# Four graph layers on one core: sums over destinations as products with equality matrices

## The chip, the cores and the metric

The kernel runs on one core of one Trainium2 chip. The metric is device time in microseconds, of which three runs and one profiled execution are given. A core has TensorE (matrix products, results in PSUM), VectorE, ScalarE (activations, copies), GpSimd (here it issues the indirect DMAs, which gather or scatter one row per partition) and SyncE (SP, here it issues all other DMAs). In the profile they are PE (PEld: its weight loads), DVE, ACT, POOL and SP.

## The reference

50,000 nodes with 128 features, 25,000 edges, sorted by destination. Four graph layers follow one another, each with a residual and a normalization:

```python
x = layernorm(x + L0(x, edge_attr_64, ...))   # msg: sigmoid(z)*leaky(z), z = [x[src], x[dst], attr] @ W.T + b, summed by dst
x = layernorm(x + L1(x, ...))                 # gat: one-head attention; here each edge's sum goes to its SOURCE node
x = layernorm(x + L2(x, ...))                 # sage: mean of x[src] by dst, twice (h = relu(mean@Wl + b + x@Wr))
x = layernorm(x + L3(x, ...))                 # att: four heads, softmax over the edges of one dst, silu, projection
```

In L1 the row read as destination is the edge's source and the other way round, so scores and sums of that layer go over equal sources. All is fp32.

## The kernel before

**Layout.** Partition p holds the 200 consecutive edges 200p to 200p+199 (125 partitions in use), so an edge's neighbour in the sorted order is the next column of the same partition. A step takes J = 4 columns: 4 tiles of 128 edges, one from each partition; 50 steps make a stage. Node stages take 8 tiles of 128 nodes a step, 49 steps. The rows of new node features live twice in a table in memory: one row per edge slot (valid at the last edge of each destination) and one per node (valid for nodes without edges in).

**Sums by destination.** `running_sum` (L1393 to L1402) lets VectorE run along the columns: acc[j] = acc[j-1] * keep[j] + row[j], where keep is 0 at a new destination; four dependent instructions a step, the first on the step before. The value at a destination's last slot is its sum; sums are dumped to memory each step (L445), since a destination that starts in one partition and ends in the next is mended after the loop: `carry` (one product with `sum_carry`), `fix_gather` and `fix_scatter` (L662 to L674), then a 51st step with the single tile FIX. In gat and att1, `spread_row` (L1461) runs backwards to hand the finished row of a destination to all of its edges.

**Where a source's row lies.** `mark_and_look_up` (L616 to L637): a map of 50,000 integers in memory is filled, 200 indirect DMAs write a slot number at each destination's node (`map_index`), then 200 look up the source of each edge into `table_index`. The first stage with edges comes after that in GpSimd's program.

**Stages.** All engines run the same list in order: nodes1 (normalization of all nodes, zeroing of the sums of gat; no gathers), msg, gat, x2 with nodes2 (dense part of both sage products), sage1 with nodes3, sage2, att1 with nodes4, the maximum of the scores (one block of instructions for all edges), att2. nodes1 has no GpSimd work and runs while the map is made. Each stage waits for what the one before has stored. In gat, sums over equal sources within a step come from products with a matrix of equal keys (TensorE transposes the broadcast keys first; the weights are split into three bf16 parts), then four indirect DMAs add rows to `gat_sums` in memory, one step after the other.

**Order.** Each engine has a software pipeline: `pipeline(engine, n, [(lag, stage, count)...])` runs, in step s, each listed stage for step s - lag, in the order of the list; that order is the engine's instruction order. Nearly all buffers are doubled (index g.b). `wait_done` waits for the same step of a producer, `wait_free` for the step two before (a doubled buffer), `wait_previous` for the step before (a single buffer), `wait_landed` and `wait_drained` for DMAs. For msg the lists are: TensorE `(1, messages), (0, transpose_ends)`; ScalarE `(3, new_x1), (1, sigmoid), (0, copy_ends), (2, x1_root)`; VectorE `(3, x1_shifts), (1, message_sums), (1, x1_sums)`. A square root on ScalarE and a Sigmoid or Silu on it use different activation tables, and the table is loaded at each switch.

## Time and profile before

| | us |
|---|---|
| median of 3 runs | 3879.22 (3862.81 to 3879.45) |
| profiled execution | 3868.1 |
| its span, first to last instruction | 3866.2 |

Busy share of the span: PE 48%, DVE 58%, ACT 57%, POOL 60%; mean granted TensorE clock 0.782 of full speed. DMA moved 657.88 MB, a mean of 170 GB/s. These shares are averages over ten stages with different limits, so they say little; the page's 40 slices and the stretches below are read stage by stage. The stages start at about: map and nodes1 14, msg 542, gat 1103, x2 and nodes2 1760, sage1 2313, sage2 2692, att1 3025, maximum 3420, att2 3430 us.

### The profile page before, as it was taken

The numbers are of one execution on the slowest core, as the hardware profiler recorded it, in microseconds if no ns is written. First come the engines' busy times: TensorE is split into PE (matmuls) and PEld (weight loads), VectorE is DVE, ScalarE is ACT, GpSimd is POOL, SyncE is SP. The second block draws the span as 40 slices with busy tenths as digits, with TensorE's granted clock in tenths as the row PEclk, the third lists the DMA queues.
The fourth block names the chain that finished last, engine by engine and source line by source line (L and its number), as shares of the span: only waits on it lengthen the run. The fifth ranks groups of instructions, "written<-read, shape, count | busy, mean of one in ns | idle before, by whom it ended". The sixth has DMA issues, their size and how long they took to land. (4 is left out here: it accounts for less than half of the span.)

```text
span 3866.2 us, 52555 instructions
## 1 busy us (share of the span) xinstructions
PE 1867.1 (48%) x9114; PEld 1415.7 (37%) x9114; DVE 2233.1 (58%) x8247; ACT 2191.4 (57%) x5081; POOL 2310.7 (60%) x2243
## 2 busy tenths in 40 slices
PE   0000026656654545454777755444677466534442
PEld 0000025556533333332554533222565455523332
DVE  4331004444466666665788845664777577778884
ACT  4551016666654434345787846775444566649996
POOL 7767777777758888874333324554665555515554
PEclk9999997676766776777899978998888777755555
DMA  6882013333333333336999957886676577734442
GB/s 202 271 266 85 0 28 109 110 111 111 111 82 64 60 61 62 61 53 221 324 341 345 350 199 256 300 302 216 210 222 220 177 238 234 229 120 131 131 131 65
DMA packets 330618, 657.88 MB, mean 170 GB/s; under 512 B 68391, under 2 KB 127590, under 8 KB 330554
## 3 DMA queue, kind: packets, MB, share of 16 engines
q1 hardware_dynamic: 237178, 541.08, 41.3%
q0 software_dynamic: 93376, 116.19, 13.8%
q14 instruction: 54, 0.44, 0.0%
q8 instruction: 10, 0.16, 0.0%
HBM read 334.08 MB, written 327.16 MB: 171 GB/s over the span
## 5 line engine op out<-in xcount | busy, mean ns | idle before, releaser
L1069 ACT ACTIVATE node_out<-node_in,n_shift,n_root 128x128 f32<-128x128 f32 (+1 forms) x1568 | 622.9, 482 | 25.2 <-DVE n_shift L1380 25.2
L653 POOL DMA_INDIRECT src_rows<-x_table,table_index x400 | 407.3, 1018 | 380.3 <-DVE acc L1402 116.7
L803 PE MATMUL ps<-ident,src_rows 128*128 128x128 f32 x400 | 91.7, 373 | 679.2 <-DMA own_rows<-in_x_dram,dst_safe_i 668.0
L1081 ACT ACTIVATE t_a<-ps 128x512 f32<-128x512 f32 (+1 forms) x202 | 118.7, 588 | 515.2 <-PE ps L803 515.2
L1357 DVE BATCH_NORM_STATS2 n_stats<-node_in 128x6 f32<-128x256 f32 (+1 forms) x784 | 279.3, 419 | 221.9 <-DMA node_in<-in_x_dram 167.1
L653 POOL DMA_INDIRECT sums<-gat_sums,dst_safe_i x200 | 189.0, 945 | 303.1 <-DVE pre L1573 237.5
L713 POOL DMA_INDIRECT gat_sums<-sums,add_idx x200 | 327.6, 1638 | 68.0 <-issue 59.7
L767 POOL DMA_INDIRECT out_dram<-new_rows,out_index x200 | 198.6, 993 | 247.7 <-ACT new_rows L1069 193.5
L803 PEld LDWEIGHTS ps<-ident,src_rows 128*128 128x128 f32 x400 | 66.2, 193 | 690.5 <-issue 627.2
L1069 ACT ACTIVATE new_rows<-pre,e_shift,e_root 128x128 f32<-128x128 f32 x602 | 247.3, 484 | 74.1 <-DMA x_table<-new_rows 50.8
L1424 DVE TENSOR_TENSOR msg<-ps,gate 128x512 f32<-128x512 f32 x50 | 34.6, 692 | 438.1 <-ACT gate L1095 438.1
L803 PE MATMUL ps<-ident,msg 128*128 128x128 f32 x602 | 119.7, 331 | 319.1 <-DVE msg L1619 160.5
L653 POOL DMA_INDIRECT src_rows<-h_table,table_index x200 | 191.1, 955 | 103.8 <-issue 58.3
L653 POOL DMA_INDIRECT src_rows<-in_x_dram,src_i x200 | 205.0, 1025 | 68.4 <-issue 67.8
L625 POOL DMA_INDIRECT node_map<-slot_i,map_index x200 | 194.7, 974 | 76.7 <-issue 59.9
L653 POOL DMA_INDIRECT own_rows<-x_table,table_index x200 | 195.5, 977 | 65.5 <-issue 55.2
L653 POOL DMA_INDIRECT own_rows<-in_x_dram,dst_safe_i x200 | 188.7, 944 | 72.5 <-issue 57.0
L637 POOL DMA_INDIRECT table_index<-node_map,src_i x200 | 188.8, 944 | 69.7 <-issue 52.5
L803 PEld LDWEIGHTS ps<-ident,msg 128*128 128x128 f32 x602 | 78.9, 166 | 386.6 <-issue 176.5
L1402 DVE SCALAR_TENSOR_TENSOR acc<-acc,keep,src_rows 128x129 f32<-128x129 f32 x400 | 141.4, 353 | 127.3 <-DMA src_rows<-h_table,table_index 73.7
L1081 ACT ACTIVATE t_b<-ps 128x512 f32<-128x512 f32 (+1 forms) x202 | 119.0, 589 | 145.9 <-PE ps L803 145.7
L866 PE MATMUL ps<-node_y,msg 128*128 128x512 f32 (+1 forms) x200 | 110.4, 726 | 158.4 <-DVE node_y L1503 158.4
(280 smaller groups left out, 6449.8 us busy)
## 6 DMA issues: line engine op xcount, KB each, us to landing
own_rows<-x_table SPq DMA_DIRECT2D x300, 256.0 KB, 3.1
x_table<-node_out SPq DMA_DIRECT2D x144, 512.0 KB
acc_dump<-acc SPq DMA_DIRECT2D x200, 264.0 KB
node_in<-x_table SPq DMA_DIRECT2D x96, 512.0 KB
x_table<-new_rows SPq DMA_DIRECT2D x150, 256.0 KB
gat_sums<-zeros SPq DMA_DIRECT2D x49, 528.0 KB, 6.6
node_sums<-gat_sums SPq DMA_DIRECT2D x48, 528.0 KB
node_in<-in_x_dram SPq DMA_DIRECT2D x48, 512.0 KB
```

Of the source, the lines that this page charges most:

```text
L625: g_.indirect_dma_start(out=node_map[:, :], out_offset=bass.IndirectOffsetOnAxis(ap=at_tile(map_index, g, j), axis=0), in_=at_tile(slot_i, ...
L637: g_.indirect_dma_start(out=at_tile(table_index, g, j), out_offset=None, in_=node_map[:, :], in_offset=bass.IndirectOffsetOnAxis(ap=at_til ...
L653: g_.indirect_dma_start(out=to[:, g.b, j, 0:width], out_offset=None, in_=tab, in_offset=bass.IndirectOffsetOnAxis(ap=indices(j), axis=0)). ...
L713: g_.indirect_dma_start(out=gat_sums[:, :], out_offset=bass.IndirectOffsetOnAxis(ap=add_idx[:, g.b, j:j + 1], axis=0), in_=sums[:, g.b, j, ...
L767: g_.indirect_dma_start(out=out[:, :], out_offset=bass.IndirectOffsetOnAxis(ap=at_tile(out_index, g, j), axis=0), in_=new_rows[:, g.b, j, ...
L803: last = te.transpose(ps[bank][g.b][:, j * F:(j + 1) * F], rows[:, g.b, j, 0:F], ident[:, :])
L866: te.matmul(ps[2][g.b][:, 0:n], msg[:, g.b, j, 0:F], same[g.b][:, j, 0:n], start=j == J - 1, stop=j == 0)
L1069: last = sc.activation(to[0:pn, g.b, j, :], rows[0:pn, g.b, j, 0:F], ACT.Identity, bias=NORM[k][2][0:pn, g.b, j:j + 1], scale=NORM[k][1][0 ...
L1081: sc.activation(to[:, g.b, 0:jn * F], ps[bank][g.b][:, 0:jn * F], ACT.Copy).then_inc(L[copied].sem, 1)
L1357: last = v.bn_stats(NORM[k][0][0:pn, g.b, j:j + 2, :].rearrange("p j c -> p (j c)"), rows[0:pn, g.b, j:j + 2, 0:F].rearrange("p j f -> p f ...
L1402: v.scalar_tensor_tensor(acc[:, g.b, j, 0:width], before, keep[:, bass.ds(g.index() * J + j, 1)], rows[:, g.b, j, 0:width], ALU.mult, ALU. ...
L1424: v.tensor_tensor(msg[:, g.b, :, 0:F], ps[3][g.b][:, :].rearrange("p (j f) -> p j f", f=F), gate[:, g.b, :, :], ALU.mult)\
```

## The change

**Layout.** A tile is now 128 consecutive edges, one per partition; 196 tiles (the last one not full), 49 steps of 512 consecutive edges. Edge and node stages have the same number of steps.

**Sums.** `build_pairs` (VectorE, in msg) compares the destination of each partition's edge with a broadcast line of the tile's 128 destinations: a 128x128 matrix of equality for each tile. It is stored to memory (`same_dst`) and read again in gat and att2 (and, times one over the count, as `mean_dst`, in the two sage stages; in att1 again `same_dst`). `rows_from_pairs` multiplies it with the 128 rows, which gives each edge the sum of its destination within the tile; `columns_from_pairs` gives the same transposed. What comes from other tiles is added by `end_sums`, `copy_of_ends` and `rows_from_links` or `columns_from_links`: the sums of the last (going back: first) destination of each of the 4 tiles and of the step before, 5 rows, times precomputed link matrices of 5 rows, loaded per step. The running sums, the spreads, the dumps, `carry`, the mends and the step FIX are gone. The sum waits in PSUM for VectorE or ScalarE, in one buffer (two banks) instead of two.

**Source rows.** The node map is gone. In msg, TensorE and VectorE find for each edge's source its place in the sorted destinations: `past_blocks` marks the blocks of 200 destinations that begin at or below it, `probe` turns the marks into the values of one block (8 bf16 products of 201 columns a step), `gaps_of` (ScalarE) and `count_past` (VectorE, with an accumulator) count within it. After msg some 25 instructions turn the count into the row number `row_i` for all edges. The key line of gat is then stored and broadcast by DMA instead of by ScalarE and a transpose.

**Other parts.** nodes1 runs inside msg's loop, step by step. In msg the inverse root is a power on GpSimd (`inverse_roots`), Sigmoid and a product become Silu, and the bias is one bf16 product. In gat the weights' sums are 10 fp32 products of one column instead of 10 bf16 ones of three. `gat_sums` has rows by slot too, and x2 reads them with direct DMAs instead of gathers. Scores and attention weights go through memory once, because the maximum over a destination is still taken with consecutive edges along a partition. Before msg, destinations are transposed, written to memory, and read back in three forms to build the link matrices.

**Lists of the engines after.** gat: TensorE `(0, spread_ends), (2, gat_project), (0, spread_links), (1, gat_tile_sums)`; ScalarE `(2, gat_copy_projected), (1, gat_copy_sums), (0, exp_scores), (0, weighted_rows)`; VectorE `(0, inverse_column), (0, cut_ends), (0, copy_of_ends), (2, add_indices), (0, inverse_rows), (0, edge_scores), (0, add_scores), (1, same_sources), (0, leaky_scores), (1, keys_apart), (0, clip_scores), (1, keys_of_first), (0, build_means)`. sage1, TensorE: `(0, ends and pairs), (2, sage_h1_rows), (0, own rows and links), (1, sage_h1)`. att2: TensorE `(0, attended_ends), (4, att_project), (0, attended_links), (3, att_back_transpose)`; VectorE `(0, cut_ends), (0, weighted_queries), (6, shifts a), (0, copy_of_ends), (2, shifts e), (4, x4_sums), (4, x4_moments), (0, attended)`. ScalarE's list in msg: `(0, gaps_of(0)), (0, copy_ends), (0, copy_ea), (0, gaps_of(1)), (1, new_nodes), (0, silu_messages), (2, new_x1)`.

```diff
-            def mark_and_look_up():
...
-                def mark(g):
-                    wait_drained(pool, L["marked"], g)
...
-                    for j in range(J):
-                        g_.indirect_dma_start(
-                            out=node_map[:, :], out_offset=bass.IndirectOffsetOnAxis(ap=at_tile(map_index, g, j), axis=0),
-                            in_=at_tile(slot_i, g, j), in_offset=None,
-                            bounds_check=N_NODES - 1, oob_is_err=False).then_inc(L["marked"].sems[g.b], 16)
...
-                def look_up(g):
...
+            def inverse_roots(i):
...
+                lo, hi = 0 if i >= 1 else J, J + DJ if i < DENSE_STEPS else J
+                if i < DENSE_STEPS:
+                    wait_done(pool, D["n_ve"], Step(i // 2, i % 2))
+                if i >= 1:
+                    wait_done(pool, L["e_ve"], Step((i - 1) // 2, (i - 1) % 2))
+                at = both_root[:, i % 2, lo:hi]
+                g_.tensor_tensor(at, at, neg_half[:, lo:hi], ALU.pow).then_inc(rt, 1)
...
+            def end_sums(L, g, rows, bank, width):
...
+                wait_previous(pe, L["ucp"], g)
+                wait_done(pe, L["ucut"], g)
+                wait_landed(pe, L["r_in"], g)
+                for j in range(J):
+                    last = te.matmul(bank[0:K5, 0:width], cuts[:, g.b, j * K5:(j + 1) * K5], rows[:, g.b, j, 0:width],
+                                     start=j == 0, stop=j == J - 1 and g.first())
+                if not g.first():
+                    last = te.matmul(bank[0:K5, 0:width], link_in[:, g.b, GROUP:R_W], ends[:, 1 - g.b, 0:width], start=False, stop=True)
+                last.then_inc(L["aggu"].sem, 1)
...
+            def rows_from_pairs(g, mats, rows, bank, width):
+                for j in range(J):
+                    te.matmul(tile_of(bank, j, width), mats[:, g.b, j, :], rows[:, g.b, j, 0:width], start=j % 2 == 0, stop=False)
+            def rows_from_links(g, bank, width, done):
+                for j in range(J):
+                    last = te.matmul(tile_of(bank, j, width), link_in[:, g.b, j * P:(j + 1) * P], ends[:, g.b, 0:width], start=False, stop=j % 2 == 1)
+                last.then_inc(done.sem, 1)
...
+            def columns_from_pairs(g, mats, rows, bank):
+                for j in range(J):
+                    te.matmul(bank[:, j * P:(j + 1) * P], rows[:, g.b, j, 0:F], mats[:, g.b, j, :], start=j == 0, stop=False)
+            def columns_from_links(L, g, bank, done):
+                wait_done(pe, L["ucp"], g)
+                te.matmul(bank[:, :], ends[:, g.b, 0:F], link_in[:, g.b, 0:GROUP], start=False, stop=True).then_inc(done.sem, 1)
...
+            def probe(h):
+                def make(g):
+                    wait_done(pe, L["probe"], g)
+                    wait_part(pe, L["dact"], g, h)
+                    for i in range(2):
+                        out_c, t = slice(i * (BLOCK + 1), (i + 1) * (BLOCK + 1)), 2 * h + i
+                        lhs = past[0:BLOCKS, g.b, t * P:(t + 1) * P]
+                        te.matmul(ps[1][:, 1, out_c], lhs, rise_hi[:, :], start=True, stop=False)
+                        last = te.matmul(ps[1][:, 1, out_c], lhs, rise_lo[:, :], start=False, stop=True)
+                    last.then_inc(L["dpe"].sem, 1)
+                return make
...
+            def message_ends(g):
+                wait_done(pe, L["msgd"], g)
+                end_sums(L, g, msg, ps[1][:, 0, 2 * P:], CNT_W)
+                wait_previous(pe, L["pre"], g)
+                rows_from_pairs(g, pairs, msg, ps[3], CNT_W)
...
+            pipeline(pe, DENSE_FULL, edges((1, message_ends), (0, probe(0)), (1, message_links), (0, transpose_ends), (0, transpose_ea),
+                                           (0, probe(1)), (0, messages)))
...
+            def cut_ends(L, mats, at):
+                def make(g):
+                    wait_landed(dve, L["s_in"], g)
+                    wait_free(dve, L["aggu"], g)
+                    v.tensor_copy(on_diagonal(g), mats[:, g.b, :, at]).then_inc(L["ucut"].sem, 1)
+                return make
...
+            def copy_of_ends(L, bank, width):
+                def make(g):
+                    wait_done(dve, L["aggu"], g)
+                    v.tensor_copy(ends[:, g.b, 0:width], bank[0:K5, 0:width]).then_inc(L["ucp"].sem, 1)
+                return make
...
+            def build_pairs(g):
+                wait_landed(dve, L["line_in"], g)
+                wait_drained(dve, L["s_out"], g)
+                wait_free(dve, L["agg"], g)
+                for j in range(J):
+                    last = v.tensor_scalar(pairs[:, g.b, j, :], line[:, g.b, j * P:(j + 1) * P], one_of(dcol, g, j), None, ALU.is_equal)
+                last.then_inc(L["sbuilt"].sem, 1)
...
+            def past_blocks(g):
+                wait_landed(dve, L["srow_in"], g)
+                wait_free(dve, L["dpe"], g)
+                v.tensor_scalar(past[0:BLOCKS, g.b, :], src_row[0:BLOCKS, g.b, :], block_from[:, :], None, ALU.is_ge).then_inc(L["probe"].sem, 1)
+            def count_past(g):
+                wait_done(dve, L["dact"], g)
+                for j in range(J):
+                    last = v.tensor_scalar(gaps[:, g.b, j, 0:BLOCK], gaps[:, g.b, j, 0:BLOCK], 1.0, None, ALU.min, ALU.add, hit4[:, g.b, j:j + 1])
...
+            pipeline(dve, DENSE_FULL, edges((0, past_blocks), (1, copy_of_ends(L, ps[1][:, 0, 2 * P:], CNT_W)), (0, build_pairs), (0, cut_pairs),
+                                            (1, x1_sums), (2, x1_shifts)) + [nodes(1, node1_shifts), nodes(0, node1_moments)]
+                     + edges((1, count_past), (0, leaky_messages)))
```

## Rows read from the trace of the kernel before

**Rows 1.** Windows (us): busy PE, PEld, DVE, ACT, POOL; granted clock, DMA share, GB/s

```profile
287.00:545.00 258.00, 0.00 (x0) 0.00 (x0) 10.22 (x38) 20.35 (x54) 191.16 (x203) 1.00 0.12 35
550.00:1075.00 525.00, 332.82 (x1764) 298.81 (x1764) 236.08 (x621) 323.12 (x526) 387.64 (x394) 0.72 0.36 108
1075.00:1103.00 28.00, 10.46 (x44) 9.15 (x44) 12.33 (x38) 15.07 (x30) 3.83 (x4) 0.56 0.23 79
1110.00:1750.00 640.00, 320.86 (x1496) 210.46 (x1496) 413.06 (x2245) 261.99 (x797) 511.79 (x391) 0.71 0.39 60
1760.00:2291.00 531.00, 375.38 (x1862) 254.06 (x1862) 399.76 (x1580) 400.52 (x985) 189.02 (x200) 0.87 0.88 316
2313.00:2665.00 352.00, 183.93 (x776) 101.39 (x776) 213.71 (x768) 255.88 (x624) 178.88 (x188) 0.95 0.86 288
2692.00:2990.00 298.00, 202.29 (x1208) 170.00 (x1208) 206.25 (x773) 132.83 (x330) 191.06 (x200) 0.83 0.69 214
3030.00:3415.00 385.00, 227.30 (x1156) 211.04 (x1157) 273.00 (x677) 252.08 (x624) 206.23 (x190) 0.72 0.69 227
3460.00:3840.00 380.00, 172.59 (x648) 131.01 (x648) 302.48 (x957) 343.13 (x640) 197.25 (x199) 0.54 0.40 122
```

**Rows 2.** Instructions on the node map, and first gathers (ns min/median/max, starts in us)

```profile
L625 POOL DMA_INDIRECT node_map<-slot_i,map_index x200: 969/972/1107, 13.8 to 280.2; - x100
L637 POOL DMA_INDIRECT table_index<-node_map,src_i x200: 938/944/1000, 287.2 to 538.8; - x100
...
L653 POOL DMA_INDIRECT src_rows<-in_x_dram,src_i x200: 939/945/1463, 542.1 to 1067.6; - x100
```

**Rows 3.** GpSimd's timeline in msg and gat (start us, us, what, idle before)

```profile
802.90 0.94 POOL L653 DMA_INDIRECT own_rows<-in_x_dram,dst_safe_i  x1 [0.30 <-issue]
...
1401.65 1.56 POOL L713 DMA_INDIRECT gat_sums<-sums,add_idx  x1 [0.30 <-issue]
```

**Rows 4.** TensorE's timeline in msg, gat, nodes2, sage1 and att2

```profile
800.10 0.39 PE L843 MATMUL ps<-w0d_t,t_b 128*128 128x128 f32 x2
800.32 0.39 PE L844 MATMUL ps<-w0e_t,t_e 65*128 65x128 f32 x2
...
1398.97 4.05 PE L866 MATMUL ps<-node_y,msg 128*128 128x512 f32 x8 [7.32 <-DVE node_y L1503]
1402.85 0.41 PE L873 MATMUL ps<-w_parts,same_bf 128*128 128x3 bf16 x10
...
2100.51 1.98 PE L908 MATMUL ps<-node_x2t,w1r_t 128*128 128x512 f32 x4 [0.73 <-ACT node_x2t L1159]
...
2505.70 0.65 PE L803 MATMUL ps<-ident,msg 128*128 128x128 f32 x4 [1.85 <-DVE msg L1619]
2506.19 0.60 PE L803 MATMUL ps<-ident,own_rows 128*128 128x128 f32 x4
...
3600.76 2.08 PE L1035 MATMUL ps<-outw_sb,t_a 128*128 128x128 f32 x8
```

**Rows 5.** VectorE's timeline in msg, gat and sage1

```profile
807.06 0.69 DVE L1424 TENSOR_TENSOR msg<-ps,gate 128x512 f32<-128x512 f32 x1 [4.25 <-ACT gate L1095]
...
1400.65 0.28 DVE L1475 CUSTOM_DVE_ANT_0 junk<-own_rows,vdst_bc 128x128 f32<-128x128 f32 x1
...
1400.86 0.28 DVE L1475 CUSTOM_DVE_ANT_0 junk<-own_rows,vdst_bc 128x128 f32<-128x128 f32 x1
...
1409.25 1.92 DVE L1503 TENSOR_SCALAR node_h<-ps,key 128x128 f32<-128x128 f32 x4
...
2504.69 0.87 DVE L1619 TENSOR_SCALAR msg<-acc,edge 128x128 f32<-128x128 f32 x4
```

**Rows 6.** ScalarE's timeline in gat, sage1 and att2

```profile
1407.40 1.27 ACT L1125 ACTIVATE msg<-acc,edge 128x128 f32<-128x128 f32 x4
...
2504.55 3.18 ACT L1069 ACTIVATE node_out<-node_in,n_shift,n_root 128x128 f32<-128x128 f32 x8
...
3605.48 1.28 ACT L1249 ACT_TABLE_LOAD   x1
```

More of the change, by code:

```diff
@@ L100, in wait_part @@
 def wait_part(eng, signal, g, part):
-    eng.wait_ge(signal.sem, signal.per * g.index() + (signal.base + part))
+    if not (g.first() and signal.base + part == 0):
+        eng.wait_ge(signal.sem, signal.per * g.index() + (signal.base + part))
 def wait_free(eng, signal, g):
@@ L114, in wait_previous @@
 def wait_previous(eng, signal, g):
-    if not (isinstance(g.k, int) and g.index() == 0 and signal.base == 0):
+    if not (g.first() and signal.base == 0):
         eng.wait_ge(signal.sem, signal.per * g.index() + signal.base)
@@ L406, in gnn_program @@
                 flow[layer][n] = Signal(sem(n), 0, per)
-        LAYER_NO = {n: i for i, n in enumerate(("msg", "sage1", "sage2", "att2"))}
-        FIX = Step(STEPS // 2, 0)
         block = ctx.enter_context(nc.Block())
```

1538 lines of the change are left out of this document (778 added, 760 removed).

## The prediction

> **What bounds the kernel now.** I read the busy times of each engine in stretches cut at the first and last instruction of each stage [rows 1], then what touches the node map [rows 2], then, stage by stage, the timelines of the engines. In most stretches no engine is full, so the bound changes from stage to stage and has to be found in the order of one step. Up to 542 us the path holds one thing only: GpSimd issues 200 scattered writes into the node map (13.8 to 280.2) and 200 look-ups (287.2 to 538.8), and the first gather of the message stage starts at 542.1 [rows 2]. TensorE does nothing there [rows 1]. From then on all is a chain of stages that wait for each other's tables, each a loop of 50 steps. GpSimd paces two of them: a gather costs 0.94 us and 0.30 us of issue, 1.25 us together, and an accumulating scatter 1.56 and 0.30, 1.9 us [rows 3]; 8 gathers are 10.0 us of a message step of 10.6 us, 4 gathers and 4 scatters are 12.6 us of an attention ("gat") step of 12.9 us. ScalarE paces sage1 (7.0 us) and att1 (7.8 us), where 8 node tiles take 3.2 us in one go [rows 6], and att2 (7.6 us), 90% busy [rows 1], with two activation-table loads of 1.28 us in each step [rows 6]. sage2 (6.0 us) is paced by gathers, x2/nodes2 (10.8 us) by ScalarE and the DMA engines together (88% of their time, 316 GB/s) [rows 1]. Step times here are a stretch's length by its steps (msg 525 us by 49.7, att2 380 by 50). After four of the stages one partial sum per partition is mended with nearly all engines idle, as from 1075 to 1103 [rows 1].
>
> **What goes.** The map: 528 us between the first mark and the first gather. What lay hidden under it (nodes1 and the zeroing of the sums) now has to lie in the message stage. The four mends, 26 to 28 us each, of which a plain drain of 10 to 15 us stays each time. One edge step of 50 per stage. In the loops: VectorE's running sums, 4 of 0.46 us each step in msg, sage1, sage2 and att2, the spreads in gat and att1, five bf16 splits in gat, the dump of the sums.
>
> **What comes on TensorE.** Each edge stage gets, per step, 4 or 5 products that sum the tile ends (129 to 132 columns, 5 rows of output), 4 with the equality matrices, and 4 short ones for the links, or one of 512 columns. Prices at the full clock: fp32 product with 128 moving columns 0.222 us (two instructions), transpose 0.122 us, 512 columns 0.92 us; at half clock twice that [rows 4]: the message products start 0.22 us apart (800.10, 800.32), four transposes 0.49 us apart (2505.70, 2506.19), two products of 512 columns take 1.98 us with their tail, four of 128 columns at half clock 2.08. An operand of 5 rows or columns gets no discount: the 65-row product takes the 0.39 us of the 128-row one [rows 4]. So end sums cost 1.1 us, pairs 0.9, links 0.9.
>
> VectorE gets small copies (0.2 us each), one build of 4 matrices (0.87 us, as 4 scalings of 128 columns [rows 5]), and in msg the search: a comparison of 512 columns (0.69 us, as the product of that width [rows 5]) and 4 counts of 200 columns with an accumulator, 0.4 us each (between the 0.21 from start to start for 128 and 0.69 for 512 columns [rows 5]).
>
> **The msg step.** I follow the loop from one finished message tile (0). End sums to 1.1, pairs 2.0, half of the search 2.4 (4 bf16 products of 201 columns, 0.1 us each; bounds 0.03 to 0.22 us), links 3.3, nine to ten transposes 4.55, search again 4.95. ScalarE: the last copy-out ends at 5.4, so the 13 message products run 5.5 to 8.4. But ScalarE has 2 gap rows (0.9 us) and then the 8 node tiles (3.2 us) ahead of the Silu: 9.5. Silu 10.1, VectorE's leaky product 10.9, with semaphore gaps 11.2. GpSimd: 8 gathers 10.0 us, 0.3 for the settling, and a power of 128x12 that replaces root and inverse. No row shows a power on GpSimd; its end below is 0.2 us (VectorE's scaling of a 128-column row [rows 5]), above 1.9 us (its own longest kind [rows 3]); I take 0.8, nearer the small one, since it has 12 columns: 11.2 us too. The table loads of this stage go; they were not its bound. The DMA engines: per step 3.5 MB (two node tensors 1.0, zeros 0.8, two broadcast lines 0.5, gathers 0.5, rows, pairs and edges 0.65) against 3.4 MB in the x2 step at 10.8 us and 88% [rows 1]. So they are close to full too, and node rows are loaded late (that load stands last in SP's queue, behind a store that waits for the last ScalarE work of the step before). I add 0.4: 11.6 us at full clock. 5.5 us of the loop are TensorE's.
>
> **The gat step.** The sums now stand in one PSUM tile, so the next step's pairs wait for ScalarE's weighted rows. Loop from the source sums (0): ScalarE copy 0.7, exp 0.95, 4 weighted rows 2.2 (1.27 [rows 6]); TensorE pairs, projection, links 4.95; VectorE scores (8 of 0.21 [rows 5]) and additions 7.1, equality of sources 8.9 (1.92 from PSUM [rows 5], a little less from SBUF), TensorE tile sums 2.3 us (4.05 at half clock [rows 4]) and 10 products of one column, 1.2 us. These ten replace bf16 ones that took 0.41 us together at half clock [rows 4]; the ends are that and 2.2 (full price of a 128-column product), and I take a transpose's 0.12 each, since that too loads new fp32 weights each time. 12.4, with gaps 12.9: what GpSimd needs anyway, 6.2 of it TensorE's. The Trainium skill, "TensorE: Matmul & The Clock Gate", section "Weight-path perf modes", says that fast weight load is not to be had for fp32, which speaks against this edit; by it alone the ten would go toward the 2.2 us, 1 us a step or 49 us. The bf16 row (0.04 us each) fits it, and no row shows the fp32 form.
>
> **The others.** x2: the same traffic, sums now by direct load: 545 us for its whole stretch of 553. sage1: TensorE's own list grows to 5.75 us, but the loop goes over ScalarE: relu 0.7, nodes 3.05, copies 0.97, then 2 products of 1.85 together: 6.7 (1.85 TensorE's). sage2: TensorE's list is 5.5 us and becomes the bound. att1: without 4 spreads of 0.46 the loop gate, products, shift, nodes, copies is 6.3 us and about 0.5 us of waiting for node rows: 6.8 (3.0 TensorE's). att2: VectorE loses 1.85 us, but its loop now holds TensorE twice: weighted queries 1.05, end sums and copy 2.5, pairs and projection 4.4, then x4 sums and moments 6.1, attended rows 8.2 (3.2 TensorE's); so this stage is slower, though the table loads stay hidden in it.
>
> **The clock.** Granted clock [rows 1] against the share of a step that TensorE's list of now takes at full price (att2: 4 transposes, 4 products and a short bias product, 1.7 of 7.6 us): att2 22% .54, gat 31% .71, att1 35% .72, msg 39% .72, sage1 48% .95, sage2 50% .83, x2 57% .87. The new loops have 56 to 85% of such work. I take 0.88, so TensorE's part of a loop is 1.14 of its price: 12.4, 13.75, 6.95, 6.25, 7.2 and 8.6 us. Sum 55.15 x 49 = 2702 us. The Trainium skill ("TensorE: Matmul & The Clock Gate", "What's actually happening") says that the default is throttled and activity releases it; by that alone all stages would be at 2.4 GHz and the sum that of the first rival below.
>
> **The sum.** Loops 2702. Around them 757: start 45 (lines written to memory, read back by tiles, link matrices made and stored, against 13.8 before the first mark), msg fill and drain 15, row numbers and key line 15, gat 20, x2 545, sage1 15, sage2 15, att1 12, maximum 50 (45 before, and scores and weights go through memory once), att2 25. Span 3459, with the 1.9 us around it 3461. The profiled execution took 3868.1, the median of the runs is 3879.2, 1.003 of it: 3470 us, 10.5% less.
>
> **The rivals.** (a) TensorE at full clock wherever it is dense: loops 51.7 x 49 = 2533, total 3300. The rise with density speaks for it, sage2's .83 at 50% against it. (b) The levels stay what each stage has now (.72, .71, .95, .83, .72, .54), because the loops still leave stretches of 2 to 3 us without TensorE: 61.5 x 49 + 757 = 3770, with the ratio 3780. For it: sage2 and att1, which have such stretches, against sage1. Both are the forecast with another clock. (c) Slower: the serial loops keep TensorE at 1.2 GHz for most of the edge stages, as att2's .54 shows for a loop with one burst per step. Mean c costs (51.7 + 25.3(1/c - 1)) x 49 + 757; it passes 3866 at c = .68. At .60 the time is 4130. Against it: only one stage of the kernel is under .7, the one with least TensorE work. (d) The copies gained nothing since the node traffic, formerly under the map, makes the DMA engines the bound of msg: at 3.3 us a MB (msg now: 36% of 10.6 us for 1.16 MB) 3.5 MB take 11.5 us; if gathers then land 3 us late each step, msg is 15.4 and the time 3620. For it is the share of .88 in x2, against it that x2 moves 316 GB/s without such lateness.
>
> **Chances.** Forecast (3400 to 3600) 0.57, (d) and other late loops to 3720 0.14, (b) 0.12, (a) 0.08, (c) 0.09. Range 3300 to 3790: it takes in (a) and (b), the price of the power (39 us either way), that of the ten products (49) and the lateness. A difference under 0.5% (19 us) can't be told from no change: faster 0.89, within 0.02, slower 0.09.
>
> **What would show it.** No instruction on a node map, and the first gather before 30 us. msg steps of 12 to 13 us with ScalarE or TensorE releasing VectorE, gat steps of 13 to 14.5 us, sage2 near 6.2 with TensorE over 80% busy, att2 at 8 to 9 us instead of 7.6. Granted clock of .8 or more in the edge stages; under .7 in msg and gat would prove the clock step wrong. A power over 1.6 us, or VectorE waiting for node rows in most msg steps, would prove the msg step wrong. A time above 3870 would make the prediction wrong as a whole.

## The result and the profile after

The changed kernel takes 4586.7 us (median of 10 runs, 4567.1 to 4607.0) against 3873.8 of the kernel before (10 runs): 1.184 times as long, 95% interval 1.1814 to 1.1866. The forecast was 3470. The profiled execution took 4594.6, its span is 4592.8. The forecast's third rival (the serial loops keep TensorE at 1.2 GHz, 4130 us at a mean clock of .60) names the direction and half of the mechanism, not the size. The first stage does gain: the loads of gat begin at 824 us, where the kernel before reached gat at 1103. The stages from gat on then take about 1000 us more than they did.

Stretches of the changed kernel, cut as in [rows 1] and with the same columns: msg, gat, x2, sage1, sage2, att1, att2.

```profile
60.00:800.00 740.00, 622.00 (x3301) 513.58 (x3302) 360.91 (x1480) 385.39 (x956) 471.45 (x420) 0.69 0.71 228
860.00:1740.00 880.00, 677.23 (x2917) 523.55 (x2917) 343.30 (x2036) 122.39 (x425) 478.43 (x369) 0.59 0.39 83
1762.00:2285.00 523.00, 370.77 (x1862) 251.19 (x1862) 385.92 (x1470) 401.43 (x980) 0.20 (x1) 0.89 0.88 318
2335.00:2820.00 485.00, 337.62 (x1468) 189.18 (x1467) 107.76 (x407) 246.37 (x597) 166.08 (x176) 0.82 0.59 198
2840.00:3270.00 430.00, 362.97 (x1949) 252.18 (x1949) 113.47 (x422) 130.04 (x321) 183.70 (x195) 0.82 0.48 146
3320.00:3915.00 595.00, 381.60 (x1850) 274.34 (x1851) 227.97 (x555) 257.51 (x599) 177.50 (x180) 0.69 0.64 162
3975.00:4560.00 585.00, 395.39 (x1877) 276.63 (x1875) 258.44 (x913) 326.56 (x613) 174.08 (x178) 0.68 0.28 79
```

The map is gone and the message stage starts at 14.6 us instead of 542. x2 is as it was. A step of every edge stage is longer, TensorE is busy for 64 to 84% of each stage, and its granted clock is .59 to .82. Busier stages did not bring the .88 of the forecast: gat went from 50% busy at .71 to 77% busy at .59, sage1 from .95 to .82 [rows 1]. Part of the 77% is the low clock itself, since the profile counts a product at half clock for about twice as long (2.29 and 4.27 us for the same ten, below).

Steps in us, here and below: the time between the first and last run of an instruction that comes once per step (VectorE's leaky product, score sum, residual sum or product, in sage1 ScalarE's relu), by the number of steps between; the kernel before without its step for the mended sums. "Full clock" is the forecast's loop with TensorE at 2.4 GHz; "at its clock" is the same loop with TensorE's part of it divided by the granted clock measured in the stage.

```
        before  forecast  full clock (TensorE's part)  at its clock  after
msg      10.7    12.4      11.6 (5.5)                   14.1          15.4
gat      12.5    13.75     12.9 (6.2)                   17.2          18.55
sage1     7.3     6.95      6.7 (1.85)                   7.1          10.5
sage2     5.9     6.25      5.5 (5.5)                    6.7           8.8
att1      8.0     7.2       6.8 (3.0)                    8.15         12.8
att2      7.4     8.6       8.2 (3.2)                    9.7          11.5
sum      51.8    55.15     51.7                         62.95         77.55
```

Over 49 steps the loops take 3800 us instead of 2702; what lies around them takes 793 instead of 757. So 1098 of the 1134 us of error in the span are in the loops. By the table 382 us of it (7.8 x 49) are the clock, and 715 (14.6 x 49) are loops that were drawn too short. The experiments had to show whether both are real.

One gat step of the changed kernel (start us, duration, engine, line, tiles, in brackets the idle time before and who ended it):

```profile
1298.04 4.55 PE L941 MATMUL ps<-node_hy,msg 128*128 128x512 f32 x8 [3.85 <-DVE node_hy L1652]
...
1302.42 2.29 PE L945 MATMUL ps<-edge,node_hy 128*128 128x1 f32 x20
...
1304.64 1.04 PE L819 MATMUL ps<-own_rows,cuts 128*5 128x129 f32 x8
1304.88 0.17 ACT L1223 ACTIVATE source_sums<-ps 128x4 f32<-128x4 f32 x1 [11.05 <-PE ps L945]
...
1306.96 2.06 PE L827 MATMUL ps<-own_rows,pairs 128*128 128x129 f32 x8 [0.88 <-issue]
1308.81 1.92 PE L954 MATMUL ps<-w_gat_sb,t_c 128*128 128x128 f32 x8
1310.65 2.08 PE L831 MATMUL ps<-ends,link_in 5*128 5x129 f32 x8
...
1312.78 0.16 DVE L1613 COPY inv<-ps 128x4 f32<-128x4 f32 x1 [6.27 <-PE ps L831]
...
1315.17 1.27 DVE L1652 TENSOR_SCALAR node_hy<-line,keys 128x128 f32<-128x128 f32 x4 [0.19 <-issue]
...
1316.66 2.07 PE L941 MATMUL ps<-node_hy,msg 128*128 128x512 f32 x2 [3.93 <-DVE node_hy L1652]
```

This is the loop of the forecast, link by link: source sums, pairs, projection, links, scores, equality (L1652), tile sums. TensorE, VectorE and ScalarE take turns and each waits for the other. The clock changes within the step: the tile sums are at half clock, the products of one column and the ends (L819) at full clock, and pairs, projection and links at half clock again, 1.9 to 2.1 us each where the forecast's price at full clock is 0.9.

att1, one step. VectorE's cut of the next step's matrix (L1489) stands behind its whole list, and TensorE can't begin before it:

```profile
3606.79 0.27 DVE L1489 COPY cuts<-pairs 128x4 f32<-128x4 f32 x1
...
3607.12 1.87 PE L819 MATMUL ps<-own_rows,cuts 128*5 128x128 f32 x8 [4.57 <-DVE cuts L1489]
...
3614.98 0.69 DVE L1756 TENSOR_TENSOR pre<-new_rows,gate 128x512 f32<-128x512 f32 x1 [5.17 <-ACT gate L1308]
...
3620.20 0.17 DVE L1489 COPY cuts<-pairs 128x4 f32<-128x4 f32 x1 [0.33 <-issue]
3620.42 1.87 PE L819 MATMUL ps<-own_rows,cuts 128*5 128x128 f32 x8 [4.78 <-DVE cuts L1489]
```

### The profile page after: what moved, and what is told of

It is laid out like the page before. It is cut to its first block, busy times and chain, and to the rows that moved or that the text cites. A ratio compares the mean times of both kernels' runs of the same rounds, so it can differ in the third digit from the quotient of the medians.

```text
span 4592.8 us, 64705 instructions
## 1 busy us (share of the span) xinstructions
PE 3263.4 (71%) x15747; PEld 2360.9 (51%) x15747; DVE 1903.2 (41%) x7653; ACT 1945.8 (42%) x4662; POOL 1767.5 (38%) x1641
## 4 chain that ended last, share of the span: by engine, by line
PE 20%; DVE 9%; DMA 9%; issue 5%; ACT 3%; SPq 3%; DVEq 1%; POOL 0%; ACTq 0%; POOLq 0%
DMA gate<-mean_dst 7%; PE ps L819 5%; PE ps L836 3%; PE ps L827 2%; ACT node_out L1160 2%; PE ps L1085 1%; PE ps L1129 1%; PE ps L822 1%; DVE n_stats L1439 1%; SPq L484 1%; DVE node_in L1767 1%; PE ps L1091 1%; PE ps L840 1%; DVE pre L1756 1%; DVE a_stats L1439 1%
## 5 line engine op out<-in xcount | busy, mean ns | idle before, releaser
L685 POOL DMA_INDIRECT src_rows<-x_table,row_i x392 | 379.4, 968 | 1285.2 <-DMA x_table<-new_rows 549.4
L1160 ACT ACTIVATE node_out<-node_in,n_shift,n_root 128x128 f32<-128x128 f32 (+1 forms) x1176 | 467.2, 482 | 31.1 <-DVE n_shift L1456 31.1
L769 POOL DMA_INDIRECT out_dram<-new_rows,out_i x196 | 192.7, 983 | 499.9 <-ACT new_rows L1160 444.3
L819 PE MATMUL ps<-msg,cuts 128*5 128x129 f32 (+1 forms) x784 | 152.2, 359 | 315.1 <-DVE msg L1814 205.1
L941 PE MATMUL ps<-node_hy,msg 128*128 128x512 f32 (+3 forms) x392 | 222.4, 747 | 185.0 <-DVE node_hy L1652 185.0
L819 PE MATMUL ps<-own_rows,cuts 128*5 128x129 f32 (+1 forms) x784 | 163.9, 380 | 243.6 <-DVE cuts L1489 243.6
L685 POOL DMA_INDIRECT src_rows<-h_table,row_i x196 | 184.9, 943 | 286.8 <-PE ps L840 188.0
L819 PEld LDWEIGHTS ps<-msg,cuts 128*5 128x5 f32 x784 | 75.8, 106 | 374.6 <-issue 279.3
L819 PE MATMUL ps<-src_rows,cuts 128*5 128x128 f32 x784 | 131.3, 324 | 186.1 <-DVE cuts L1489 155.2
L685 POOL DMA_INDIRECT own_rows<-in_x_dram,dst_i x196 | 186.3, 950 | 193.7 <-DVE pre L1538 147.6
L819 PEld LDWEIGHTS ps<-own_rows,cuts 128*5 128x5 f32 x784 | 80.6, 112 | 324.8 <-DVE cuts L1489 241.3
L831 PE MATMUL ps<-ends,link_in 5*128 5x129 f32 (+1 forms) x1176 | 237.3, 359 | 0.0
L685 POOL DMA_INDIRECT own_rows<-x_table,row_i x196 | 190.6, 973 | 85.8 <-issue 57.9
L819 PEld LDWEIGHTS ps<-src_rows,cuts 128*5 128x5 f32 x784 | 69.8, 99 | 289.8 <-DMA link_in<-links 140.3
L831 PEld LDWEIGHTS ps<-ends,link_in 5*128 5x128 f32 x1176 | 201.2, 253 | 29.3 <-issue 21.5
```

The costliest lines, as they stand in the source:

```text
L685: g_.indirect_dma_start(out=to[:, g.b, j, 0:width], out_offset=None, in_=tab, in_offset=bass.IndirectOffsetOnAxis(ap=indices(j), axis=0)). ...
L769: g_.indirect_dma_start(out=out[:, :], out_offset=bass.IndirectOffsetOnAxis(ap=at_tile(out_i, g, j), axis=0), in_=new_rows[:, g.b, j, :], ...
L819: last = te.matmul(bank[0:K5, 0:width], cuts[:, g.b, j * K5:(j + 1) * K5], rows[:, g.b, j, 0:width], start=j == 0, stop=j == J - 1 and g.f ...
L831: last = te.matmul(tile_of(bank, j, width), link_in[:, g.b, j * P:(j + 1) * P], ends[:, g.b, 0:width], start=False, stop=j % 2 == 1)
L941: te.matmul(ps[2][:, g.b, 0:n], msg[:, g.b, j, 0:F], same[g.b][:, j, 0:n], start=j == J - 1, stop=j == 0)
L1160: last = sc.activation(to[0:pn, g.b, j, :], rows[0:pn, g.b, j, 0:F], ACT.Identity, bias=NORM[k][2][0:pn, g.b, j:j + 1], scale=root[0:pn, j ...
```

## The experiments

All start from the changed kernel, except one that starts from the kernel before. Ratios are to the kernel before on the same chip; differences in us, where no other run is named, are to the 4586.7 of the changed kernel. The two theories: A, the clock (TensorE's work on the loops runs at 1.2 GHz); B, the turns (the order of the work puts waits into the loops, whatever the clock).

**Loads earlier (e1_loads).** SP's list: sage1's node load one step later, its stores too; sage2's second load of own rows one step later.

```
-  [nodes(0, load_nodes(D, y_nodes, 0, "n_row")), nodes(2, store_nodes(D, x3_table, SLOTS))] + edges((3, store_slots(L, h1_table)))
+  [nodes(1, load_nodes(D, y_nodes, 0, "n_row")), nodes(3, store_nodes(D, x3_table, SLOTS))] + edges((4, store_slots(L, h1_table)))
-  (0, load_own(L, L["pre"], x2_table, own2_rows, L["own2"]))
+  (1, load_own(L, L["pre"], x2_table, own2_rows, L["own2"]))
```

> Only the order of SP's queue changes: in sage1 the node loads and stores stand one step later in it, in sage2 the load of the second own rows does. Theory (matrices from memory are asked for late, because their load stands behind an entry that waits for the end of an earlier step): sage1 falls from 10.4 us a step to about 7.5, sage2 from 9.0 to about 6.6, the whole kernel by about 250 us to 4335. Rival (TensorE at a low clock is the bound there: it is busy 84% of sage2): both stages stay within 0.5 us a step, the whole within 50 us of 4587.

4527.5 us, 1.170 [1.1657, 1.1744]: 60 us less, not 250. sage1 went to 9.6 and sage2 to 8.5. The chain of waits of this kernel in sage1 shows the next bound (start us, duration, what):

```profile
2554.32 6.89 DMA src_rows<-x_table,row_i
...
2571.23 2.80 ACT node_out L1160 x7
...
2574.20 4.06 DMA node_in<-y_nodes
2578.28 1.43 DVE n_stats L1439 x4
```

A node load can start only when ScalarE has normed the rows of two steps before, and its 4.1 us, the statistics and the cut behind them stand in a loop over two steps. The matrix load was a small part.

**The cut of att1 first (e2_cut_att1).** VectorE's list in att1: copy of the ends one step later and first, then the cut, products and all node work one step later.

```
-  edges((0, cut_ends), (0, copy_of_ends), (1, products), (1, score_sums)) + [nodes(1, shifts), nodes(0, nodes_x3_more)]
+  edges((1, copy_of_ends), (0, cut_ends), (2, products), (2, score_sums)) + [nodes(2, shifts), nodes(1, nodes_x3_more)]
```

> Only VectorE's order in att1 changes: the four-element copy that the end sums wait for comes one step earlier, the rest of its list one step later. Theory (TensorE and VectorE take turns, since that copy stands behind all of VectorE's work on the step before): att1 falls from 12.4 us a step to about 9, the kernel by about 165 us to 4420. Rival (TensorE's own list at the half clock, some 9.6 us, or late loads set the step): less than 1 us a step, under 50 us.

4680.3 us, 1.2105 [1.2077, 1.2133]: att1 went to 14.9 us, slower. The timeline of this kernel shows why:

```profile
3607.62 0.46 SPq L472 DMA_DIRECT2D out_dram<-node_out  x1
...
3609.09 0.68 SPq L497 DMA_DIRECT2D pairs<-same_dst  x1
...
3615.35 0.17 DVE L1489 COPY cuts<-pairs 128x4 f32<-128x4 f32 x1 [9.64 <-DMA pairs<-same_dst]
```

The cut now waits for its matrix. That load stands in SP's queue behind the store of the node rows, which ScalarE makes only after VectorE's node shifts, and these I had put a step later. The cut was rightly named, and moved so that another queue took its place.

**8 products more (e3_warm).** In gat and att2 TensorE gets 8 fp32 products of 128 columns per step whose results nobody reads.

```
+  def keep_warm(n, out):
+      def make(g):
+          for _ in range(n):
+              te.matmul(out, ident[:, :], lower[:, :], start=True, stop=True)
+      return make
-  (0, spread_links), (1, gat_tile_sums)
+  (0, spread_links), (0, keep_warm(8, ps[1][:, 0, 384:512])), (1, gat_tile_sums)
...
-  (0, attended_links), (3, att_back_transpose)
+  (0, attended_links), (3, att_back_transpose), (0, keep_warm(8, ps[0][:, 1, 384:512]))
```

> Eight needless products of 128 columns are added on TensorE per step in gat and in att2, where it waits for VectorE anyway; nothing is taken away. Clock theory (the bursts after a wait run at the half level, and that is what these stages lose): the granted clock rises, gat falls from 18.4 us a step to 14 or less, att2 from 12.0 to about 9.5, the kernel by 300 us or more. Rival (the steps are long because the chain through VectorE and ScalarE is, at any clock; or the added products do not lift the clock): gat and att2 stay or get longer by up to 1 us, the kernel by 0 to 100 us.

4425.6 us, 1.1455 [1.1426, 1.1484]: 161 us less with 784 products more. Windows of gat and att2 in this kernel:

```profile
870.00:1640.00 770.00, 677.08 (x3521) 561.50 (x3521) 333.18 (x1947) 116.27 (x405) 465.89 (x358) 0.73 0.44 93
3930.00:4390.00 460.00, 375.07 (x2312) 298.77 (x2312) 229.03 (x807) 299.83 (x565) 171.17 (x175) 0.84 0.32 90
```

The clock went from .59 to .73 and from .68 to .84, the steps from 18.55 to 16.8 and from 11.5 to 10.3. The order was untouched and work was only added, so part of the loss is the clock.

**No block search (e4_no_search).** The two probes, the gap rows and the counts of msg are left out; sources take their rows from the node tables, so values differ.

```
-  edges((1, message_ends), (0, probe(0)), (1, message_links), (0, transpose_ends), (0, transpose_ea), (0, probe(1)), (0, messages))
+  edges((1, message_ends), (1, message_links), (0, transpose_ends), (0, transpose_ea), (0, messages))
```

> The block search for the sources' rows is left out of the message stage (all sources then take their node row, so values differ; the gathers stay as many). If the search lies on the loop (4 products before the links, 4 before the message products, two pairs of rows on ScalarE, the counts on VectorE), msg falls from 15.2 us a step to 12.5 or 13 and the kernel by about 120 us. If the DMA engines (71% of their time, 228 GB/s) or GpSimd's gathers (10.4 us) set it, it falls by less than 1 us a step, under 50 us.

4465.1 us, 1.1555 [1.151, 1.160]. Only msg changed: 15.4 to 13.1 us a step, 113 us. Its window:

```profile
60.00:680.00 620.00, 470.65 (x2892) 389.10 (x2890) 266.94 (x944) 314.61 (x759) 474.07 (x419) 0.83 0.76 249
```

So the search costs 2.3 us a step, 113 us in all, and it took the place of 528 us of map; the search itself pays. The clock rose from .69 to .83 with fewer products, and TensorE's busy share fell from 84 to 76%. By the forecast's own measure, the work at full price as a share of the step, that share was nearly the same (7.85 of 15.4 us, 7.05 of 13.1), so neither measure foretold the rise.

**Products in all stages (e5_warm_all)**: msg 8 a step, gat 24, sage1 and sage2 8, att1 16, att2 24 (in gat and att2 in two lots of 12). **The same on the kernel before (e6_before_warm)**: msg 12, gat 16, att1 12, att2 12.

```
+  wait_free(pe, L["cp_a"], g)
+  keep_warm(16, ps[2][g.b][:, 0:F])     # gat_tile_sums of the kernel before, ahead of its waits for data
```

> The changed kernel with idle-filling fp32 products of 128 columns, whose results nobody reads, in six stages: msg 8 a step, gat 24, sage1 8, sage2 8, att1 16, att2 24. They add 88 x 49 products, some 0.22 us each at full clock (950 us of TensorE work) and remove nothing. Theory A (the stages are long because TensorE's work on their loops runs at 1.2 GHz): every granted clock rises above .85, and the stages fall: gat to 14 us a step, att2 to 9.5, att1 to 11, msg to 13.5, sage1 and sage2 by 0.5; 4120 us. Theory B (the loops are long because of their turns, whatever the clock; what 8 products gave was the cover of particular waits): the added products stand in the loops and it takes 4400 to 4700 us.

> The kernel before with such products: msg 12 a step, gat 16, att1 12, att2 12, each written into the bank that the step's own products overwrite. Theory A, taken further: the kernel before would gain from a higher clock too; but its gat (640 us) and att2 (380 us) wait for GpSimd's scatters and for DMAs, and not for TensorE, so that the time stays at 3830 to 3880 us although the granted clocks rise to .85 and more. If TensorE is on its loops as it is in the changed kernel, it takes 3600 to 3700 us, and the change must be set against that.

e5: 4217.1 us, 1.0893 [1.087, 1.0916], 370 less; granted .91 to 1.00 in all edge stages, and the steps are 13.5, 16.8, 9.8, 8.7, 10.3, 10.55. Theory A holds for about half of the loss of 713 us, but at nearly full clock the loops are 18 us a step above the forecast's full-clock column. That points to the turns too; it does not show them by itself, since the added products are in these 18 us. e6: 3918.0 us, 1.0119 [1.0098, 1.014]. The kernel before gains nothing from these products. Its msg, gat and att2 went to .86 or .87 with steps within 0.1 us of what they were; att1 went from 8.0 to 8.9 us a step, which is 43 of the 50 us of loss, so for att1 a gain from the clock may be hidden under the products' own time. Its gat, with and without the products (kernel before, then e6):

```profile
1140.00:1730.00 590.00, 297.64 (x1384) 194.84 (x1383) 381.72 (x2067) 240.71 (x736) 477.99 (x364) 0.71 0.39 61
```

```profile
1140.00:1730.00 590.00, 431.47 (x2881) 345.68 (x2881) 383.23 (x2074) 242.52 (x738) 479.06 (x365) 0.87 0.39 61
```

.71 to .87, and the stage takes the same 12.5 us a step; att2 went from .54 to .86 at 7.4 us a step. What the low clock costs depends on whether TensorE is on the loop; the change put it there.

**Order alone (e7_order), and gat's edit of it alone (e11_gat_same).** e7: the loads of e1, and

```
   gat:  -  (0, inverse_column), (0, cut_ends), (0, copy_of_ends), ..., (0, edge_scores), (0, add_scores), (1, same_sources), ...
         +  (0, inverse_column), (0, cut_ends), (1, same_sources), (0, copy_of_ends), ..., (0, edge_scores), (0, add_scores), ...
   att1: -  (0, cut_ends), (0, copy_of_ends), (1, products), (1, score_sums), nodes(1, shifts), nodes(0, nodes_x3_more)
         +  (0, cut_ends), (0, copy_of_ends), nodes(1, shifts), nodes(0, nodes_x3_more), (2, products), (2, score_sums)
   att1 SP: store_scores 3 -> 4
```

> The changed kernel with the order of work alone changed, no product added: the loads of the first experiment; att1: VectorE's products and score sums one step later and last in its list, so that the next step's cut columns stand ahead of them; gat: the equality of equal sources before the ends of the run are copied, not after the scores. Theory B: gat loses the 3.4 us of equality and rank sums from between spread rows and tile sums, 18.4 to 15.5 us a step (-140 us), att1 12.4 to 9.5 (-140), the loads -60: 4240 us. Theory A: TensorE is the bound at its clock of .6, so gat stops at 17 and att1 at 11: 4400 us.

> The changed kernel with one edit: in gat, VectorE's equality of equal sources and its rank sums stand ahead of the copy of the ends instead of behind the scores. Turns theory: that 3.4 us stood between TensorE's spread rows and its tile sums, and with it out of the way gat takes 13.3 to 14 us a step instead of 18.4: -220 to -250 us, 4340 us; msg and the other stages as they were.

e7: 4176.0 us, 1.0784 [1.076, 1.0808], 411 less. e11: 4312.4 us, 1.1154 [1.1128, 1.1181], 274 less by one entry moved in one list, with gat at 12.9 us a step and all else as it was. The window of gat in e11:

```profile
860.00:1430.00 570.00, 534.07 (x2728) 418.53 (x2727) 316.21 (x1892) 114.23 (x396) 455.78 (x348) 0.71 0.58 123
```

TensorE is 94% busy, GpSimd 80% with 0.30 us of issue before each of its instructions: hardly a gap is left. Moved early, the equality opens the loop as a whole, not only by its own 3.4 us: the tile sums of one step no longer wait for the scores of the next, and TensorE's turn and VectorE's can lie side by side. That fits a gain larger than expected. The clock rose with it, from .59 to .71; but e7, with the same order and .66, has the same 12.9 us a step.

**Both (e8_order_warm)**: the order of e7 with the products of e5.

> The order of e7 and the products of e5 together. If clock and turns both count, the two gains add up: 3850 to 3950 us, about the kernel before. If either is the whole of it, it is no better than the better of the two.

3980.6 us, 1.0303 [1.0276, 1.033]: 606 less, against 370 and 411 for either alone. Neither cause is the whole of it. Its gat, with 24 products per step, took 14.8 us instead of e7's 12.9:

```profile
760.00:1440.00 680.00, 680.00 (x5034) 598.71 (x5034) 339.49 (x1980) 117.60 (x410) 473.51 (x362) 0.96 0.50 105
```

Here TensorE is 100% busy at .96, and the added products are the bound.

**Order taken further, with fewer products (e9_order2_warm), and without any (e10_order2); then more products where the clock was still low (e12_best).**

```
   att2 VectorE: (0, attended), last   ->  (1, attended), ahead of copy_of_ends
   msg VectorE:  (1, count_past), (0, leaky_messages)  ->  (0, leaky_messages), (1, count_past)
   att1 SP:      node load 0 -> 1, store_q 2 -> 3, store_scores 4 -> 5, node store 2 -> 3
   products a step, msg/gat/sage1/sage2/att1/att2:  e9 4/0/3/3/8/16,  e10 none,  e12 8/0/8/3/16/16
```

> The best version that the runs so far point to. The order of e7, and: att2's VectorE takes the attended rows one step later and ahead of the copy of the ends; att1's loads of own rows and matrix no longer stand behind the load of nodes in SP's queue; msg's VectorE makes the messages ahead of the count of the search. Idle-filling products: msg 4 a step, gat none (with 24 it took 15.1 us a step in e8 against 13.3 without in e7), sage1 and sage2 3, att1 8, att2 16. Expected by the count of both causes: msg 12.5, gat 13.3, sage1 8.3, sage2 7.5, att1 9, att2 9.5 us a step, against e8's 13.0, 15.1, 8.6, 8.3, 9.9, 11.1: 5.9 x 49 = 290 less than e8, 3700 us. If the turns of att2 and msg aren't what bounds them, 3850.

> The same order without any added product. Both causes at work: at clocks of .65 to .75 it takes some 150 to 250 us more than the one with them, 3900 to 3950. If the order alone had been the cause and the clock only its shadow, the two are within 1%.

> e9 with more idle-filling products where its stages stand behind e8's: msg 8 instead of 4 a step (e9 14.0 us a step at a granted clock of .86, e8 13.0 at .95), sage1 8 instead of 3 (9.6 at .86 against 8.6 at 1.00), att1 16 instead of 8 (10.2 at .91 against 9.9 at 1.00). If the number of products sets a stage's clock and the clock its time, 2.3 x 49 = 110 us less than e9: 3700 us, .957 of the kernel before. If those stages are bound by their turns now, no change from e9's .986.

e9: 3817.1 us, 0.9862 [0.9836, 0.9888]. e10: 4011.4, 1.0347 [1.0312, 1.0382]. e12: 3743.2 us, 0.9667 [0.9641, 0.9693], faster than both kernels. In us a step:

```
            msg    gat    sage1  sage2  att1   att2   sum
after       15.4   18.55  10.5   8.8    12.8   11.5   77.55
e10         15.0   13.0    9.6   8.5    10.0    9.7   65.8
e12         12.9   13.15   8.4   7.2     9.3    8.9   59.85
before      10.7   12.5    7.3   5.9     8.0    7.4   51.8
```

Order gives 11.7 us a step and the added products 5.9 on top. The two are not fully apart: with the order alone the clock rose too, in gat from .59 to .66 and in att1 from .69 to .82 (e10). Windows of e12 in the order of the first fence, without x2:

```profile
60.00:650.00 590.00, 521.75 (x3910) 446.05 (x3908) 342.44 (x1423) 361.15 (x916) 461.92 (x409) 0.93 0.86 273
730.00:1360.00 630.00, 621.17 (x2945) 486.60 (x2944) 336.44 (x2024) 123.97 (x431) 491.23 (x372) 0.66 0.57 116
...
1930.00:2320.00 390.00, 371.85 (x2225) 250.60 (x2224) 113.02 (x415) 245.29 (x595) 175.26 (x186) 1.00 0.74 245
2370.00:2700.00 330.00, 324.90 (x2135) 233.52 (x2134) 108.85 (x402) 126.11 (x313) 171.46 (x182) 0.98 0.62 180
2750.00:3200.00 450.00, 448.38 (x3426) 370.81 (x3426) 227.88 (x559) 262.15 (x622) 184.30 (x184) 1.00 0.80 219
3290.00:3710.00 420.00, 412.84 (x3204) 352.88 (x3203) 247.59 (x863) 310.92 (x599) 175.36 (x179) 1.00 0.36 104
```

GpSimd is now the pace of gat and very nearly of msg. Its timeline in msg, at the end of one step's gathers, and its waits in gat (us in total, times, longest):

```profile
406.49 0.95 POOL L685 DMA_INDIRECT own_rows<-in_x_dram,dst_i  x1 [0.30 <-issue]
407.47 2.30 POOL L707 TENSOR_TENSOR both_root<-both_root,neg_half 128x12 f32<-128x12 f32 x1
409.95 1.02 POOL L685 DMA_INDIRECT src_rows<-in_x_dram,src_i  x1 [0.18 <-DVE pre L1545]
```

```profile
POOL gat_sums L736 <- issue: 51.0, 165, 0.7
POOL own_rows L685 <- issue: 49.1, 161, 0.3
POOL gat_sums L736 <- ACT sums L1238: 11.7, 5, 3.1
```

8 gathers of 1.25 and a power of 2.3 with its gaps are 12.5 us of msg's 12.9. In gat, GpSimd waits for others in 17 us of 580 only, so that TensorE, 99% busy at .66, is level with it but does not hold it up. In msg it waits 23 us of 585; the DMA engines are .86 busy beside it, and their part was not tested.

## Why the prediction was wrong

Two steps of it failed. The clock step took .88 and the edge stages got .59 to .82. The drawing of the loops, that is, which waits stand in them, was 14.6 us a step too short even at the measured clock, most of all in att1, sage1 and sage2. The rest of the sum (the map, x2, what lies around the loops) came out within 36 us.

**What goes: right.** No instruction touches a node map, the first gather is at 14.6 us, x2 takes 546 us in all (forecast 545), and what lies around the loops 793 us (forecast 757).

**The clock: wrong.** The step read a rise of the granted clock with TensorE's share of a step out of seven stages of the kernel before and took .88. Measured are .59 to .82. By the table that cost 382 us; the products of e5 gave back 370, those of e12 against e10 268. The three start from different kernels, and the last two hold the time of the added products, so they show that the cost is real and roughly how large. The points of [rows 1] could not carry a line: sage1 before was at .95 and sage2 at .83 with nearly the same share. And the share itself came out lower than forecast, because the steps came out longer: by the forecast's prices (for gat's ten products the 2.3 us measured) TensorE's list is an estimated 8.4 of 18.55 us in gat, 7.85 of 15.4 in msg, 5.75 of 10.5 in sage1 and 5.5 of 8.8 in sage2, 45 to 62%. Even so gat's share rose from 31 to 45% while its clock fell from .71 to .59. The loops of turns left TensorE waiting 3.9 us in the gat steps shown and 4.6 to 4.8 in the att1 steps shown. The Trainium skill ("TensorE: Matmul & The Clock Gate", "What's actually happening") says that activity releases the throttle. e3 and e5 agree in direction; e12's gat (99% busy, an estimated 64% at full price, .66) beside e4's msg (76% busy, 54%, .83) shows that neither share of a stretch tells the level. Why gat's clock stays low even when TensorE hardly rests, no run here shows.

**The price of the clock: half wrong.** The forecast divided TensorE's part of a loop by the mean clock of the stage. But a mean does not say which products are slow. In the gat step above the tile sums, behind 3.9 us of waiting, are at 1.2 GHz, and so are pairs, projection and links, which stand behind a gap of 0.9 us only; the mean of the stage is .59. In att1 the ends behind 4.6 us of waiting took 1.87, in att2 those behind 4.3 us took 1.92. What this does to a loop as a whole was not separated from the turns.

**gat: the loop was right**, and its price at the measured clock (17.2) is near the 18.55. The mis-sized term is the ten products of one column: I took a transpose's price, 1.2 us together at full clock. They take 2.29 us at full clock and 4.27 at half (two steps of e12's gat), so the loop's 17.2 becomes 19 us, and the term more than covers the rest:

```profile
1002.16 4.27 PE L952 MATMUL ps<-edge,node_hy 128*128 128x1 f32 x20
...
1014.81 2.29 PE L952 MATMUL ps<-edge,node_hy 128*128 128x1 f32 x20
```

That is the price of ten products of 128 columns, the upper end of my range. The Trainium skill ("TensorE: Matmul & The Clock Gate", "Weight-path perf modes"), which has no fast weight load for fp32, pointed toward the 2.2 us; the trace agrees with 2.29. What the forecast did not ask is whether the loop had to be: it took the place of the equality in VectorE's list as given, and e11 opened it by moving that entry, for 274 us.

**msg: two terms.** The power on GpSimd has a median of 2.31 us; I took 0.8, between 0.2 and 1.9, so it fell outside my bounds, and the text had named 1.6 as the mark of a wrong step. And GpSimd cannot run ahead: its gathers of own rows wait for VectorE's sums, which wait for TensorE's links, 148 us in all. One of these waits (changed kernel):

```profile
506.54 0.94 POOL L685 DMA_INDIRECT own_rows<-in_x_dram,dst_i  x1 [4.55 <-DVE pre L1538]
```

The forecast had GpSimd's list (11.2 us) and the loop side by side; they are partly in a row. Its floor is 12.5, and e12 reaches 12.9. Rival (d) had a grain of truth: VectorE waits for node rows in 38 of 49 steps, 73 us in all, which the forecast had also named as a sign of a wrong msg step. It is not the bound: the DMA engines are .71 busy here, and e12 goes 2.5 us a step faster with .86.

**att1: the largest miss**, 12.8 against 8.15 at its clock, 228 us. The loop over gate, products, shift and nodes lacked its last link: the cut of the next step's matrix behind all of it, and from there TensorE's ends, pairs, queries and keys. So the loop holds TensorE's list and VectorE's in a row. e7 and e10 take it to 10.9 and 10.0 by order alone (VectorE's list and SP's, not tried apart; the clock rose with them from .69 to .76 and .82); e2 had failed through the queue.

**sage1 and sage2**, 3.4 and 2.1 us a step above the price at their clock, 270 us. The forecast had no term for the matrices' and the node rows' loads on the loop. e1 shows that their order in SP's queue is worth 60 us of it, and its chain of waits in sage1 runs over the node load's round trip (ScalarE, 4.1 us of DMA, statistics); how much of the rest that trip costs no run shows. The clock and the products gave 1.2 and 1.3 us a step more (e10 to e12). What remains at full clock in e12 (8.4 and 7.2) is mostly TensorE's own list, with its share of added products: it is 95 and 98% busy. How much of it is list and how much are the added products I did not separate.

**att2**: the loop was rightly drawn, TensorE twice in it; 9.7 at its clock against 11.5. At full clock with the order as it was 10.55 (e5, with 24 added products in it), with the attended rows moved 9.7 at .66 (e10), with both 8.9.

**The chances.** 0.09 for slower was too little for a sketch of six loops of which none had been run. The forecast and rivals (a), (b) and (c) all rested on one drawing of the loops at different clocks, so the range of 3300 to 3790 held no case in which the loops were longer, except msg in (d).

## What to carry to other kernels

Work moved to an engine that is half busy (TensorE 48% before) is free only if that engine is not put between two others: first write the order lists of all engines side by side, and follow each value of step s+1 that stands behind the list of step s. Where a new producer must come first (a cut, an equality), its place in the list can decide more than its cost: one entry moved was worth 274 us here. Price a serial TensorE loop at both levels of the clock: here that gives 51.7 and 77.0 us a step. That the second is near the measured 77.55 is luck, since the clock was .59 to .82 and the turns made up the rest; but it would have put "slower" inside the range. Then test with added products: if the time falls, the clock is on the loop; if it does not, as in the kernel before, either it is not or the products cost as much as they give, which a smaller number of them can tell.

## What the runs showed of the hardware

- Adding 784 products to two stages made the kernel 161 us faster; the granted clock went from .59 to .73 and .68 to .84.
- In the kernel before, 16 added products a step took gat's clock from .71 to .87 and 12 took att2's from .54 to .86, and neither step changed (12.5 and 7.4 us).
- The same stage of TensorE can be 99% busy at .66 (e12's gat) and 100% busy at .96 (e8's gat, 24 products a step more).
- An fp32 product of one column costs about as much as one of 128: 0.23 us at full clock (ten took 2.29 us), against 0.22.
- A power of 128x12 on GpSimd takes 2.31 us at the median (2.27 to 3.15), more than an accumulating scatter's 1.59.
- A matrix load of 256 KB took 5.0 us from issue to landing at the median (`mean_dst`, changed kernel). In e2, where such a load stood in SP's list behind a store that waited for the end of a step, VectorE waited 9.6 us for it and the step went from 12.8 to 14.9 us.
